# Attention in another order: weighted sums in the scores' tiling, maxima by duo at first, normalisation on ScalarE, nine weight buffers

## The diff under test

The weighted sums contract over 64 rows, with 128 columns of `ex` as weights, in the tiling of the scores. A row half of the array writes one of two PSUM banks at a time: first each half its own bank (`own_halves`), later, behind a semaphore, the other half's (`other_halves`). Two duos share a pair of banks and are divided together. The first four maxima, scores and exponentials go duo by duo, in an order written out (`OPENING`); the rest in turns of a half, the sums of a half one turn later. ScalarE computes the full normalised values (`norm_full`, `token_norm(0)`), and GpSimd the low part of the value weights. The values of batch 0 are one float32 product. The last batch's last two duos are added into `end_acc`, which is added to `acc` by TensorE. The expert weights have nine raw buffers in place of three.

```diff
-TURNS = range(-2, HALVES + 1)
-MAX_ROWS = C + 2
-GROUPS = [(0, 1, 2), (3, 4, 5), (6, 7)]
+TURNS = range(2, HALVES + 1)
+STEP = 32
+MAX_ROWS = C + STEP + 1
...
+OPENING = [("G", 0, 0), ("S", 0, 1), ("S", 1, 2), ("G", 1, 0), ("M", 0, 3), ("P", 0, 1), ("M", 1, 3), ("P", 1, 2), ("S", 2, 3), ("V", 0, 0), ("S", 3, 1),
+           ("M", 2, 3), ("G", 2, 2), ("P", 2, 3), ("M", 3, 1), ("P", 3, 0), ("V", 1, 1), ("S", 4, 2), ("S", 5, 0), ("G", 3, 2), ("S", 6, 1), ("M", 4, 0)]
...
-        w_raw = [sb(f"w_raw{q}", [P, W_COLS]) for q in range(3)]
+        w_raw = [sb(f"w_raw{q}", [P, W_COLS]) for q in range(EXPERTS)]
...
             def hi_scores(banks, s):
...
+                if m < 2:
+                    for ib in range(JB):
+                        for g in range(2):
+                            rows = rows_of(g)
+                            mm = pe.matmul(banks[:, g, N * ib:N * ib + N], xh[b][rows, P * ib:P * ib + P], kh[m % 3][rows, x, :], start=(ib == 0), stop=(ib == JB - 1))
+                    return mm
...
-            def weighted(d):
...
-                    for ib in range(JB):
-                        for jb in range(JB):
-                            for q in range(0, P, C):
-
-                                mm = pe.matmul(units[q:q + C, JB * heads.index(h) + ib, :], ex[d % 4][:, g, jb, P * ib + q:P * ib + q + C], u[b % 2][:, jb, h, :],
-                                               start=(jb == 0), stop=(jb == JB - 1))
-                    mm.then_inc(av_filled, 1)
+            def half_sums(d, last):
+
+                b, k = divmod(d, 4)
+                crossed = 1 if last else 0
+                alone = d >= DUOS - 2
+                for ib in range(JB):
+                    for jb in range(JB):
+                        for g in range(2):
+                            rows = rows_of(g ^ crossed)
+                            mm = pe.matmul(sum_units(d)[:, g, JB * (k % 2) + ib, :], ex[d % 4][rows, g, jb, P * ib:P * ib + P], u[b % 2][rows, jb, 2 * k + g, :],
+                                           start=(not last and ib + jb == 0 and (alone or k % 2 == 0)), stop=(last and ib + jb == 2 and (alone or k % 2 == 1)))
+                return mm
+
+            def own_halves(r):
+
+                if not 0 <= r < DUOS // 2:
+                    return
+                for d in (2 * r, 2 * r + 1):
+                    pe.wait_ge(exp_done, max(d, 2) + 1)
+                    if d % 4 == 0:
+                        pe.wait_ge(u_done, d // 4 + 1)
+                    if d % 2 == 0:
+                        need(pe, norm_done, r)
+                    mm = half_sums(d, False)
+                mm.then_inc(own_filled, 1)
+
+            def other_halves(r):
+
+                if not 0 <= r < DUOS // 2:
+                    return
+                pe.wait_ge(own_filled, r + 1)
+                for d in (2 * r, 2 * r + 1):
+                    half_sums(d, True).then_inc(av_filled, 1)
...
             for n in TURNS:
                 ring("P", 2 * n)
-                ring("S", 2 * (n + 1) + 1)
+                ring("S", 2 * n + 3)
                 ring("G", n + 2)
-                weighted(2 * n - 1)
-                ring("P", 2 * n + 1)
...
-                ring("S", 2 * (n + 2))
...
-                weighted(2 * n)
-                ring("M", n + 1)
+                if n == HALVES:
+                    last_sums()
+                    break
+                own_halves(n - 1)
...
+                ring("P", 2 * n + 1)
...
+                ring("S", 2 * n + 4)
+                other_halves(n - 1)
+                ring("M", n + 3)
...
+            def norm_full(b):
+                act.wait_ge(shift_done, b + 1)
+                act.activation(xn[b][:, :], xc_s[:, b, 0, :], ACT.Identity, bias=shift[:, b:b + 1], scale=rstd[:, b:b + 1]).then_inc(xn_done, 1)
...
+            def pair_divided(r):
...
+                dve.wait_ge(av_filled, 2 * r + 2)
+                dve.reciprocal(rz[:, b, half, :, :], sum_units(2 * r)[:, :, :, C]).then_inc(rz_done, 1)
...
+                dve.tensor_tensor(o[b % 2][:, half, :, :, :], sum_units(2 * r)[:, :, :, 0:C],
+                                  rz[:, b, half, :, :].unsqueeze(3).broadcast_to([P, 2, 2 * JB, C]), ALU.mult).then_inc(norm_done, 1)
```

More of the change, by code:

```diff
@@ L33 @@
 EARLY = 4
-BUSY = {"start": 15, "products": 3, "keys": 4, "weights": 4, "values": 2}
+BUSY = {"start": 15, "products": 4, "keys": 3, "scores": 4, "maxima": 4, "last": 8}
 G_BUFS = LAG + 1
@@ L39 @@
 UC = C + 1
[L42 removed]
+K_ID, K_EARLIER = 0, P
 K_GATE = K_EARLIER + E_ROUTED ** 2
@@ L143, in build @@
         zeros = sb("zeros", [P, 1], F32R)
-        nmax = [sb(f"nmax{q}", [P, JB, P], F32R) for q in range(2)]
-        mx = [sb(f"mx{q}", [P, N], F32R) for q in range(2)]
+        nmax = [sb(f"nmax{q}", [P, JB, P], F32R) for q in range(3)]
+        mx = [sb(f"mx{q}", [P, N], F32R) for q in range(3)]
         ex = [sb(f"ex{q}", [P, 2, JB, N]) for q in range(4)]
-        rz = sb("rz", [P, B, HEADS * JB])
-        o = [sb(f"o{q}", [P, HEADS, JB, C]) for q in range(2)]
+        rz = sb("rz", [P, B, NG, 2, 2 * JB])
+        end_acc = sb("end_acc", [P, JB, 2, C])
+        o = [sb(f"o{q}", [P, NG, 2, 2 * JB, C]) for q in range(2)]
         acc = [sb(f"acc{t}", [P, JB, 2, C]) for t in range(PAIRS)]
@@ L200, in gate_and_up @@
             return [by_tokens(e)[:, :, m, :] for m in range(2)] if e < EARLY else [by_pairs(gate_of(e)), by_pairs(up_of(e))]
[L203 to L208, removed]
+        py = [pa, [ring_banks[:, q, 0, :] for q in LATER[0:2]]]
+        mprod = ring_of("S", 0)[:, :, 0:HEADS // 4 * C].rearrange("p i (k c) -> p i k c", c=C)
+        nprod = ring_of("S", 1)[:, :, 0:HEADS // 2 * C].rearrange("p o (k c) -> p o k c", c=C)
+        wvo_in, small_in, c0_in, x0_in, xc1_in, xc_in, xr_in = (sem(f"{n}_in") for n in ("wvo", "small", "c0", "x0", "xc1", "xc", "xr"))
         wqk_in = [sem(f"wqk_in{i}") for i in range(2)]
-        w_in = [sem(f"w_in{q}") for q in range(3)]
+        w_in = [sem(f"w_in{q}") for q in range(EXPERTS)]
         consts_done = sem("consts_done")
@@ L223, in build @@
         sel_done = sem("sel_done")
+        sel_zeroed = sem("sel_zeroed")
+        nf_done = sem("nf_done")
+        shift_part = sem("shift_part")
+        shift_done = sem("shift_done")
+        m_filled = sem("m_filled")
+        v0_filled = sem("v0_filled")
         bn_done = sem("bn_done")
@@ L353, in _ @@
             sp.dma_start(xc_s[:, 2:B, :, :], xc[:, 2:B, :, :]).then_inc(xc_in, 16)
[L354 to L358, removed]
+            for e in range(EXPERTS):
+                if e == 1:
+                    sp.dma_start(xr[:, :, :], xres).then_inc(xr_in, 16)
+                if e > 1:
+                    sp.wait_ge(w_in[e - 2], 16)
+                sp.dma_start(w_raw[e][:, :], w_all[e, :, :]).then_inc(w_in[e], 16)
             for t in range(PAIRS):
@@ L395, in ring @@
                     return
[L396 to L402, removed]
+                assert next(order)[:2] == (use, i)
+                if BEFORE[use, i]:
+                    last, j = BEFORE[use, i]
+                    pe.wait_ge(*{"P": (exp_done, j + 1), "S": (max_done, j + 1), "G": (kl_done, j + 1), "V": (u_done, j + 1), "M": (mi_done, j + 1),
+                                 "Y": (res_done, j + 1), "X": (xt_done, j + 1)}[last])
+                product = {"P": duo_scores, "S": hi_scores, "G": keys, "V": values, "M": max_rows, "Y": turn_sums, "X": turn_tokens}[use]
                 product(ring_of(use, i), i).then_inc(ring_filled, 1)
@@ L424, in values @@
                 if b == 0:
-                    keep_busy(BUSY["weights"], banks)
-                    pe.wait_ge(nl_done, 1)
+                    pe.wait_ge(nf_done, 1)
+                    for jb in range(JB):
+                        rows = rows_of(jb)
+                        mm = pe.matmul(banks[:, jb, :], xc_s[rows, 0, 1, P * jb:P * jb + P], nf[rows, :, :].rearrange("r h c -> r (h c)"), start=True, stop=True)
+                    return mm
+                pe.wait_ge(nl_done, 1)
                 pe.wait_ge(cl_done, b + 1)
@@ L435, in hi_scores, with max_rows @@
             def hi_scores(banks, s):
-                m, ib = divmod(s, JB)
+                m, x = divmod(s, JB)
                 b = m // 2
-                if s == 0:
-                    keep_busy(BUSY["keys"], banks)
                 pe.wait_ge(kh_done, m + 1)
                 pe.wait_ge(xh_done, b + 1)
+                if s == 0:
+                    pe.wait_ge(ml_done, 2)
                 if s == 1:
-                    pe.wait_ge(ml_done, 2)
+                    pe.wait_ge(nf_done, 1)
+                if m < 2:
[4 more added lines that the diff above has]
+                    return mm
                 for g in range(2):
                     rows = rows_of(g)
-                    mm = pe.matmul(banks[:, g, :], xh[b][rows, P * ib:P * ib + P], kh[m % 3][rows, :, :].rearrange("r p j -> r (p j)"), start=True, stop=True)
```

(240 more changed lines are left out.)

261 lines of the change are left out of this document (129 added, 132 removed).

## The program it belongs to

```python
# x: (32, 64, 256), ctx: (32, 64, 256), float32; 8 heads of 64
x = x + tanh(g0) * xattn(layernorm(x), ctx, Wq, Wkv, Wout, bout)
x = x + tanh(g1) * moe(layernorm(x), gate_w, w1, w2, w3, ws1, ws2, ws3)

def xattn(x, context, ...):      # per batch: 64 channels, 256 positions
    q = einsum('oc,bcn->bon', Wq, x)
    k, v = split(einsum('oc,bcm->bom', Wkv, context), 2, axis=1)
    sim = einsum('bhdi,bhdj->bhij', q, k)
    out = einsum('bhij,bhdj->bhid', softmax(sim), v)
    return einsum('oc,bcn->bon', Wout, out) + bout[None, :, None]

def moe(x, ...):                 # 8 routed experts, top 2, and a shared one
    weights, idx = top_k(softmax(xf @ gate_w.T), 2)
    y = sum over e of comb[t, e] * ((silu(xf @ w1[e].T) * (xf @ w3[e].T)) @ w2[e].T)
    return y + (silu(xf @ ws1.T) * (xf @ ws3.T)) @ ws2.T
```

## Where the time went without the edit

| | before |
|---|---|
| time, median of 3 (lowest to highest) | 96.22 us (95.05 to 97.0) |
| profiled execution: span of the slowest core | 94.6 us (cores 90.0 to 94.6) |
| TensorE busy | 84.7 us, 90% |
| VectorE, ScalarE, GpSimd busy | 63.9, 48.7, 44.8 us |
| chain that ended last, share of TensorE | 74% |

### One profiled run, no edit

The page is one execution under the profiler, slowest core; times in us unless marked ns, Lnnn a source line. Parts: engine busy times, 40 slices in busy tenths (PEclk is TensorE's granted clock), DMA queues, the critical chain, the costliest instruction groups (busy, mean ns, idle before and its releaser), DMA issues.

```text
span 94.6 us, 2788 instructions; the slowest of 8 cores (90.0 to 94.6 us)
## 1 busy us (share of the span) xinstructions
PE 84.7 (90%) x1134; PEld 70.6 (75%) x1134; DVE 63.9 (68%) x154; ACT 48.7 (51%) x87; POOL 44.8 (47%) x61
## 2 busy tenths in 40 slices
PE   6779998789999999999999995699959999999850
PEld 3355755569799887889858884599839989999830
DVE  2044696699699866996789955137446499776980
ACT  3233226957779577775964770860022534648500
POOL 3019603606949890598804995095020003376720
PEclk9999999999999999999999999958996699999999
DMA  1849898000050335004150022000000000000003
GB/s 20 160 110 178 272 308 267 12 0 7 0 166 7 49 121 156 17 0 115 62 166 7 0 64 112 0 0 0 7 0 0 0 0 0 0 0 7 0 0 114
DMA packets 2749, 5.93 MB, mean 63 GB/s; under 512 B 304, under 2 KB 944, under 8 KB 2736
## 3 DMA queue, kind: packets, MB, share of 16 engines
q1 hardware_dynamic: 2448, 5.38, 19.7%
q10 hardware_dynamic: 288, 0.37, 2.0%
HBM read 5.48 MB, written 0.26 MB: 61 GB/s over the span
## 4 chain that ended last, share of the span: by engine, by line
PE 74%; DVE 8%; DMA 5%; issue 4%; ACT 3%; POOL 2%; ACTq 0%; DVEq 0%
PE pa_banks L505 18%; PE ring_banks L474 13%; PE ring_banks L447 5%; DMA wqk_s<-in_wqk 5%; PE ring_banks L419 4%; PE ring_banks L431 3%; PE ring_banks L481 3%; PE ring_banks L369 3%; PE ring_banks L542 3%; PE ring_banks L565 2%; PE ring_banks L568 2%; PE ring_banks L566 2%; PE ring_banks L546 2%; PE ring_banks L543 2%; PE ring_banks L461 2%
## 5 line engine op out<-in xcount | busy, mean ns | idle before, releaser
L817 DVE TENSOR_REDUCE nmax<-ring_banks 128x4 fp32r<-128x1024 f32 x16 | 19.5, 1219 | 4.7 <-PE ring_banks L447 4.6
L673 ACT ACTIVATE ex<-ring_banks 128x1024 f32<-128x1024 f32 x16 | 16.4, 1026 | 8.1 <-PE ring_banks L481 8.0
L505 PEld LDWEIGHTS pa_banks<-u,ex 128*64 128x64 f32 x480 | 16.0, 143 | 3.4 <-issue 2.7
L1053 POOL TENSOR_TENSOR w_lo<-w_raw,w_hi 128x768 fp32r<-128x768 f32 x9 | 16.5, 1836 | 3.5 <-ACT w_hi L685 3.5
L505 PE MATMUL pa_banks<-u,ex 128*64 128x65 f32 x480 | 18.1, 231 | 0.0
L1123 POOL TENSOR_TENSOR x<-x,ys 128x256 f32<-128x256 f32 x7 | 5.2, 737 | 11.1 <-ACT ys L749 10.9
L474 PE MATMUL ring_banks<-xh,kh 64*128 64x256 f32 x64 | 7.9, 326 | 2.6 <-ACT xt L700 1.7
L1043 POOL TENSOR_TENSOR cl<-xc_s,ch 128x256 fp32r<-128x256 f32 x4 | 3.0, 738 | 15.1 <-ACT ch L638 15.1
L685 ACT ACTIVATE w_hi<-w_raw 128x768 fp32r<-128x768 f32 x9 | 7.6, 847 | 0.0
L447 PE MATMUL ring_banks<-kh,xh 64*128 64x512 f32 x32 | 7.3, 456 | 0.3 <-DVE nmax L817 0.3
L474 PEld LDWEIGHTS ring_banks<-xh,kh 64*128 64x128 f32 x64 | 4.8, 186 | 3.5 <-ACT xt L700 1.9
(11 more groups left out here) (133 smaller groups left out, 203.2 us busy)
## 6 DMA issues: line engine op xcount, KB each, us to landing
w_raw<-in_w_all SPq DMA_DIRECT2D x9, 384.0 KB, 3.4
xc_s<-in_xc SPq DMA_DIRECT2D x1, 512.0 KB, 6.6
xc_s<-in_xc ACTq DMA_DIRECT2D x1, 256.0 KB, 4.7
wqk_s<-in_wqk SPq DMA_DIRECT2D x2, 128.0 KB, 4.6
wvo_s<-in_wvo SPq DMA_DIRECT2D x1, 256.0 KB, 3.8
xc_s<-in_xc SPq DMA_DIRECT2D x1, 256.0 KB, 5.8
xr<-in_xres SPq DMA_DIRECT2D x1, 256.0 KB, 9.0
out<-x SPq DMA_DIRECT2D x2, 128.0 KB, 2.1
```

What stands on the lines that cost most here:

```text
L505: mm = pe.matmul(units[q:q + C, JB * heads.index(h) + ib, :], ex[d % 4][:, g, jb, P * ib + q:P * ib + q + C], u[b % 2][:, jb, h, :], start ...
L673: act.activation(ex[d % 4][:, :, :, :].rearrange("j g b i -> j g (b i)"), ring_of("P", d), ACT.Exp).then_inc(exp_done, 1)
L817: dve.tensor_reduce(columns, ring_of("S", s).rearrange("i g (p j) -> i g p j", j=N), AX.X, ALU.max, negate=True).then_inc(max_done, 1)
L1053: pool.tensor_tensor(w_lo[e][:, :], w_raw[e % len(w_raw)][:, :], w_hi[e][:, :].bitcast(F32), ALU.subtract).then_inc(wl_done, 1)
```

## Measured

Run time went up by 8.1%.

| | before | after |
|---|---|---|
| time, median (lowest to highest) | 96.59 us (95.05 to 97.0) | 103.47 us (102.67 to 103.83) |
| span of the slowest core in the profile | 94.6 us | 101.7 us |
| TensorE busy / its weight loads busy | 84.7 / 70.6 us | 91.8 / 82.7 us |
| VectorE, ScalarE, GpSimd busy | 63.9, 48.7, 44.8 us | 59.1, 52.2, 47.4 us |

The changed kernel is slower: the ratio is 1.081, with a 95% interval of 1.066 to 1.096. It was forecast at 102 us. The ratio compares fast runs only, and two runs of the kernel before (96.97 and 97.0 us) lay over 1.5% above its fastest, which is why it exceeds the 1.071 of the medians.

The account below looks back on a forecast made before the run. The prediction took TensorE to bound the kernel from 20 to about 57 us. It summed 96.2 - 3.2 (switches) + 12.8 (wider loads) - 2.5 (opening) = 103.3 us, lowered to 102 us for hidden loads, range 90 to 105.

Parts of the forecast that it names:

- TensorE bounds attention: From 20 to about 57 us, TensorE was said to run without a gap, with slack on VectorE and ScalarE.
- The wider loads: In the weighted sums, loads of 128 columns occupy a tile some 50 ns longer: 0.8 us a duo, 12.8 us slower.
- The switches between the scores' tiling and the sums': Around each weighted sum, no more change of tiling: 0.2 us a duo, 3.2 us saved in all.
- The opening: Before attention, working duo by duo starts the first exponential about 3 us sooner, counted as 2.5 us at the end.
- the tail: At the kernel's end, the change was put at 1 us dearer to cheaper, so counted as nothing.
- Some loads hide under neighbouring score groups: In attention, some weight loads overlap score groups beside the sums, taking the forecast from 103.3 to 102 us.
- The way to the other side: Weighted sums limited by issue, 34 ns a pair, stay at 1.08 us: about 90.5 us; chance 0.37 for over 2% faster.

## Review

### Why the prediction was right, and where its terms were off

The main cause of the slowdown is the width of the weight loads in the weighted sums. The change gives each load 64 rows and 128 columns in place of 128 rows and 64 columns, and the sums' time went with the columns: 32 loads and matmuls take 1.73 us instead of 1.08. With that one part put back the kernel took 94.54 us, with it 103.47.

- *TensorE bounds attention, so its work counts in full.* Right. In the middle of attention the chain of waits runs through TensorE without a gap in both kernels, and in one half of a batch (two duos) the time between the same groups fell from 6.46 to 5.44 us when the old tiling was put back, exactly the difference of the rows in between. VectorE became 4.8 us less busy; what that is worth by itself was not measured, and the whole rest of the change is worth about 1.5 us.
- *The wider loads cost 0.8 us a duo (two heads), 12.8 us in all.* Right in kind, too large: 1.73 less 1.08 is 0.65 us, 10.4 us in 16 duos. The mechanism is shown by three variations. With loads of 96 columns and all else equal the 32 took 1.33 us (83 ns a step, against 108 for 128 columns); with loads of 128 by 128 in the kernel before, half as many took 1.93 us (121 ns each); with 33 moving columns in place of 65 they still took 1.71 us. The prediction added the whole 50 ns between the two loads to the old step of 68 ns, but the step grew by 40. At the 0.8 ns a column that the loads of 96 and 128 columns show, I estimate 57 ns for 64 columns, so the old step was probably not all load. The Trainium skill has this rule in "TensorE: Matmul & The Clock Gate", section "LDWEIGHTS (loading the stationary operand)": a load takes its number of columns divided by 1.2, in ns, whatever the rows. By it I estimate 107 ns for 128 columns and 80 for 96; the steps of 108 and 83 ns agree, while the 121 ns of the full array lie above it, and at a granted clock of 0.50 a step of 128 columns took 203 ns (3.25 us for 32).
- *The switches between the scores' tiling and the sums' cost 0.2 us a duo, 3.2 us in all.* Too large: the group behind a sum takes 0.14 us less without the switch (0.77 against 0.91, 0.14 against 0.29), so 2.2 us in all. A price ahead of the sum, if there is one, is inside its 1.08 us. The Trainium skill, "TensorEngine Tiling (Array Packing)", section "Key Properties", says that a change of tiling mode drains TensorE; the trace agrees that there is a price, and shows 0.14 us of it behind the sum.
- *The opening gains 2.5 us, the tail nothing.* The opening's gain is too high. All the rest of the change, measured with the sums in the old tiling, is worth 1.6% of the time before, about 1.5 us (0.6 to 2.5). On the mean of the eight cores the first exponential started at 14.7 us in the profile after, 0.7 us sooner and not 3. One likely reason is the clock. TensorE was busy 2.4 to 3.4 of the 5 us from 5 to 10 us, against 3.6 to 5.0 before, and from 10 to 15 us every core was granted 0.50 to 0.67 of the clock, where before only one core was near a half. With eight filler matmuls more in the opening six cores kept the full clock, the first exponential started 1.2 us sooner and the median was 102.17 us; the interval of the ratio overlaps that of the changed kernel, so how much of the loss this is stays open. The tail was right: from the end of the last sum to the end it is 29.1 us before and 29.0 after.
- *Some loads hide under neighbouring score groups, 1 us.* Hardly: the sums stand in the chain with their full 1.73 us, and the scores behind them take 0.77 us against 0.79 behind other work. A cost that the prediction did not have goes the other way: behind the last exponential, where no other group stands between the sums' own and other halves and TensorE waits between them, the changed kernel lost 0.8 us more against the old tiling than the wider loads of three duos explain.
- *The way to the other side: 34 ns a pair of load and matmul is a limit of issue, and the sums stay at 1.08 us.* It was rightly put second. That 34 ns is the floor of a pair, and hides loads of 64 columns on two tiles, is possible and was not tested (the value products that it leans on take 1.14 us for 32, which is 36 ns); for 128 columns the load takes longer.

The sum by measured terms is +10.4 for the loads, -2.2 for the switches, +0.8 for the end of the sums, -1.5 for the rest: +7.5 us, against 6.9 us between the two medians (the ratio of 1.081, interval 1.066 to 1.096, makes it 7.8 us, 6.4 to 9.3). The prediction had +12.8, -3.2 and -2.5, less 1 us for hidden loads. Three terms were too large by a quarter to two thirds, in opposite directions, so that 102 us came out close partly by luck.

### What to carry to other kernels

With few moving columns a matmul is paid by the columns of its weight load. Splitting the contraction over row halves doubles the columns loaded for the same product, while splitting the outputs over column halves doesn't. So compare, for each tile, loads times columns before a tiling is changed to save switches: 1024 columns in the old tiling took 1.08 us, 2048 in the new one 1.73 us, and 2048 on the full array, in half as many loads, 1.93 us. Price the switch from the rows (the same group behind another tiling and behind its own, here 0.14 us behind the sum) and set it against the difference of the groups themselves.

### What the runs showed of the hardware that was not expected

- A core can be granted half the clock, 1.2 GHz, while TensorE has no idle time in the profile. In the kernel with 33 moving columns in the sums core 1 had 0.50 from 30 to 40 us with TensorE busy for all 10 us and for the 10 us ahead of them, and core 5 had 1.00 with the same work in the same stretch. That kernel ran on another chip than the other variations, and the changed kernel had 1.00 there on all its cores, so no cause is named.
- A wait for its own semaphore costs TensorE something where no other work stands between: the last 16 loads and matmuls of the sums took 1.11 us behind such a wait, and 16 in the middle 0.87.
- The loads of two row halves run side by side: 32 loads of 64 by 128 took 1.73 us, two in each step of 108 ns, and 16 loads of 128 by 128 took 1.93 us, 121 ns each. With 65 moving columns the full array was thus a little dearer than two row halves for the same product.
